# SyncE waits for one key block before it issues the rest of the opening's loads

## The diff under test

SyncE issues the loads in the same order and of the same sizes. After x of stream 0 and the blocks 0, 2, 3 and 4 it waits until block 4 (key, pairs 1 to 3) has landed. Then it issues the other seven: block 5, x of stream 1, blocks 6 and 7, `w_out`, `small` and the rest of `const`. The two loads that ScalarE issues, and all the orders of work, stay.

```diff
             sp.dma_start(x[:, 0, :, :], a["x"][0].rearrange("(t p) d -> p t d", p=P)).then_inc(x_loaded[0], 16)
 
-            for i in (0, 2, 3, 4, 5):
+            for i in (0, 2, 3, 4):
                 cols = W_PARTS[i][1]
                 sp.dma_start(raw[:, cols], a["w_qkv"][:, cols]).then_inc(w_loaded[i], 16)
+            sp.wait_ge(w_loaded[4], 16)
+            cols = W_PARTS[5][1]
+            sp.dma_start(raw[:, cols], a["w_qkv"][:, cols]).then_inc(w_loaded[5], 16)
             sp.dma_start(x[:, 1, :, :], a["x"][1].rearrange("(t p) d -> p t d", p=P)).then_inc(x_loaded[1], 16)
             for i in (6, 7):
                 cols = W_PARTS[i][1]
```

## What the kernel has to compute

```python
x = x + _layernorm(_L0_attn_ref(_layernorm(x), w_qkv, w_out, b_out))
x = x + _layernorm(_L0_ffn_ref(...))    # 8 experts, top 2, and a shared one
x = x + _layernorm(_L1_attn_ref(...))   # gated linear attention
x = x + _layernorm(_L1_ffn_ref(...))    # 16 experts, top 2, and shared ones

def _L0_attn_ref(x, w_qkv, w_out, b_out):       # 16 heads of 64
    q, k, v = jnp.split(x @ w_qkv, 3, axis=-1)  # w_qkv is 128 x 3072
    q, k, v = (to_heads(q), to_heads(k), to_heads(v))
    dots = jnp.einsum('bhid,bhjd->bhij', q, k) * SCALE
    attn = jax.nn.softmax(dots, axis=-1)
    out = jnp.einsum('bhij,bhjd->bhid', attn, v)
    ...
    return out @ w_out + b_out
```

## The kernel as it stood

| | |
|---|---|
| time, median of 3 runs | 181.81 us (181.36 to 182.47) |
| time of the profiled execution | 181.2 us |
| its span, slowest core | 179.4 us (cores 178.6 to 179.4) |
| TensorE matmul busy | 166.2 us, 93% of the span |
| VectorE busy | 157.6 us, 88% |
| ScalarE busy | 118.0 us, 66% |
| GpSimd busy | 103.3 us, 58% |
| DMA in the chain that ended last | 4% of the span |
| bytes moved | 8.98 MB, mean 50 GB/s |

### Profiler output for the unedited kernel

How to read it: one execution, slowest core, us unless ns; L and a number is a source line. 1 busy time by engine, 2 the same in 40 slices (tenths; PEclk the granted TensorE clock), 3 DMA queues, 4 the chain that set the end, 5 groups by cost and what they waited for, 6 DMA issues and landing times.

```text
span 179.4 us, 4074 instructions; the slowest of 8 cores (178.6 to 179.4 us)
## 1 busy us (share of the span) xinstructions
PE 166.2 (93%) x1306; PEld 141.8 (79%) x1306; DVE 157.6 (88%) x492; ACT 118.0 (66%) x314; POOL 103.3 (58%) x137
## 2 busy tenths in 40 slices
PE   7789999999999999998999999999799898899980
PEld 6558868787798787797899999999557377889970
DVE  1389999989999999889669898999999969789995
ACT  2248999879958999993643464586123029999830
POOL 1227978987799756973436404760740724754761
PEclk9999999999999999999999999999999999999998
DMA  4896403034343001200000000000000000000002
GB/s 98 163 337 234 136 4 132 7 130 126 120 152 103 34 0 25 112 0 0 4 0 0 5 0 0 2 4 0 0 0 4 2 0 0 4 0 0 2 5 59
DMA packets 4165, 8.98 MB, mean 50 GB/s; under 512 B 432, under 2 KB 2096, under 8 KB 4144
## 3 DMA queue, kind: packets, MB, share of 16 engines
q1 hardware_dynamic: 3568, 8.45, 15.4%
q10 hardware_dynamic: 576, 0.26, 0.5%
HBM read 8.45 MB, written 0.26 MB: 49 GB/s over the span
## 4 chain that ended last, share of the span: by engine, by line
PE 70%; DVE 11%; ACT 5%; DMA 4%; issue 4%; POOL 2%; SPq 0%; POOLq 0%; DVEq 0%
PE bank L178 19%; PE bank L173 11%; PE bank L574 9%; PE bank L561 8%; PE bank L543 7%; PE bank L661 5%; DMA raw<-in_w_qkv 4%; PE bank L669 3%; PE bank L717 2%; ACT b_part L1091 1%; DVE stats L1556 1%; ACT L1081 1%; ACT silu L1081 1%; DVE kv L1929 1%; PE bank L647 1%
## 5 line engine op out<-in xcount | busy, mean ns | idle before, releaser
L1405 POOL TENSOR_SCALAR probs<-probs,inv_sum 128x256 f32<-128x256 f32 x60 | 31.2, 537 | 9.0 <-DVE inv_sum L1677 9.0
L173 PE MATMUL bank<-yT_hi,up_hi 128*128 128x256 f32 x108 | 31.6, 293 | 0.9 <-DVE h L1853 0.7
L1043 ACT ACTIVATE probs<-bank,neg_max 128x256 f32<-128x256 f32 x64 | 30.1, 487 | 3.2 <-DVE neg_max L1672 2.9
L178 PE MATMUL bank<-yT_lo,up_hi 128*128 128x256 f32 x108 | 30.2, 280 | 0.6 <-DVE yT_lo L1586 0.6
L178 PE MATMUL bank<-yT_hi,up_lo 128*128 128x256 f32 x108 | 30.1, 279 | 0.0
L1424 POOL TENSOR_TENSOR hw_lo<-h,hw_hi 128x512 fp32r<-128x512 f32 (+1 forms) x16 | 18.1, 1144 | 10.8 <-ACT hw_hi L1156 7.0
L173 PEld LDWEIGHTS bank<-yT_hi,up_hi 128*128 128x128 f32 x108 | 20.3, 188 | 2.2 <-DVE h L1853 0.9
L1672 DVE TENSOR_REDUCE neg_max<-bank 128x2 f32<-128x512 f32 x32 | 21.4, 676 | 0.0
L178 PEld LDWEIGHTS bank<-yT_lo,up_hi 128*128 128x128 f32 x108 | 20.3, 188 | 0.8 <-DVE yT_lo L1586 0.8
L178 PEld LDWEIGHTS bank<-yT_hi,up_lo 128*128 128x128 f32 x108 | 20.3, 188 | 0.0
L1379 POOL TENSOR_TENSOR rstd_branch<-var_eps,const 128x2 f32<-128x2 f32 x8 | 6.2, 776 | 22.7 <-DVE var_eps L1565 22.7
(11 more groups left out here) (218 smaller groups left out, 501.8 us busy)
## 6 DMA issues: line engine op xcount, KB each, us to landing
raw<-in_w SPq DMA_DIRECT2D x9, 576.0 KB, 4.0
raw<-in_w_qkv SPq DMA_DIRECT2D x4, 256.0 KB, 8.2
raw<-in_w_out SPq DMA_DIRECT2D x1, 512.0 KB, 8.5
small<-in_small SPq DMA_DIRECT2D x1, 431.0 KB, 8.6
raw<-in_w_qkv SPq DMA_DIRECT2D x2, 192.0 KB, 8.0
const<-in_const SPq DMA_DIRECT2D x1, 269.0 KB, 8.6
x<-in_x SPq DMA_DIRECT2D x2, 128.0 KB, 5.6
out<-x SPq DMA_DIRECT2D x2, 64.0 KB, 1.6
```

The costliest lines, as they stand in the source:

```text
L173: pe.matmul(out, wh, xh, start=start, stop=False)
L178: ins = pe.matmul(out, lhs, rhs, start=False, stop=(stop and i == 1))
L1043: ins = act.activation(probs[:, u % 4, q * N:(q + 1) * N], at("score", u)[:, q * N:(q + 1) * N], ACT.Exp, bias=neg_max[:, u % 4, q:q + 1], ...
L1405: ins = pool.tensor_scalar(v, v, inv_sum[:, u % 4, q:q + 1], 1.0, ALU.mult, ALU.mult)
```

## Forecast, written ahead of the run

Transfers were taken to bound the opening up to 9.6 us, with TensorE busy nearly without a gap from about 15 us. 181.8 minus 0.5 gave 181.3 us, range 180.5 to 183.4 us.

## On the chip

Change in run time: +1.9%.

The changed kernel takes 185.24 us (median of 6 runs), the kernel before 181.78 us (6 runs beside it): a ratio of 1.0186, 95% interval 1.0156 to 1.0217. One of the six runs, 203.91 us, had one die at a granted clock of 0.82 and is not in the ratio. The profiled execution took 185.74 us, with spans of 180.2 to 184.0 us; before it was 181.2 us and 178.6 to 179.4 us. So the cores did not only get slower, they also drew apart.

What follows compares the result with a forecast made beforehand.

Steps and rivals of the forecast that it cites:

- holding back later loads lets the first blocks land sooner: Opening loads: with later loads held back, 640 KB of value, query and key blocks all land by about 7.5 us.
- the end of ScalarE's wait of 0.6 us for the first value block is a gain of 0.5 us: ScalarE before its split at 9.64 us: the 0.6 us wait goes, counted as 0.5 us off 181.8.
- the last query block lands 3.4 to 4.2 us after its issue: Third load behind SyncE's wait: issued near 8.4 us, it arrives at 11.8 to 12.6; ScalarE wants it at 12.82 less 0.6.
- ScalarE's slack takes up what is late: ScalarE before the key-query copy at 13.94 us: its wait of 0.50 us absorbs the last query block's lateness.
- SyncE's halt has no price of its own: SyncE halts after five loads until the second key block lands, then issues seven; the sum charges nothing for the halt.
- The path to the slower side, 183.5 us: Transfers strictly in order: last query block lands at 15.0, copy 1.7 us late, 183.5 us; slower by over 1%: chance 0.13.

## Looking back

### Why the prediction of 181.3 us was wrong

The main cause of the slowdown: the wait puts the load of the last query block (block 6, pairs 4 to 7) behind it, that block lands at 14.0 to 16.7 us instead of 11.6 to 12.7, and ScalarE, in its fixed order, splits it into its high and low part before it copies the second pair's queries and keys. On the slowest core of the profiled executions that copy started at 17.29 us instead of 13.94, 3.35 us later, and a fall of TensorE's clock added about 1.2 us to that: the span grew by 4.6 us, from 179.4 to 184.0. With block 6 alone issued ahead of the same wait the kernel took 183.77 us, with block 6 and the last key block (block 7) ahead of it 181.69, with the wait as changed 185.24 and before 181.78. The 1.9 us that block 7 costs when it alone is left behind the wait had no term in the prediction either.

- **That holding back later loads lets the first blocks land sooner: right, but less than predicted.** I had the second key block, for which SyncE waits, landing by about 7.5 us, though 4.7 us and 2 us of transfer give 6.7; the rest had no reason. It landed at 8.0 to 9.1, against 8.9 to 10.7 before. I had put the low rate of 150 GB/s at 7 us down to SyncE, which was still issuing. But the rate of 360 GB/s at 10 us before was not to be had in the first 8 us, also with SyncE halted and nothing queued behind: on the slowest core of the changed kernel, core 5, it was 149 GB/s at 5 us and 107 at 7. On core 5 the kernel before, with SyncE issuing until 8 us, moved 219 to 238 GB/s at 5 to 8 us.
- **That the end of ScalarE's wait of 0.6 us for the first value block is a gain of 0.5 us: not seen.** The wait was on one core of eight in the trace of before; the others split the block as soon as ScalarE was free. On the slowest core of the changed kernel the split started at 9.62, before at 9.64.
- **That the last query block lands 3.4 to 4.2 us after its issue: the step that failed.** The 3.4 was taken from a 64 KB load at the very start; the 4.2 had no row behind it. The block, of 256 KB, was issued at 8.8 to 10.0 us instead of 8.4 and needed 5.2 to 6.8 us. On the slowest core that made 16.7 us instead of 11.8 to 12.6. Only the first two loads behind the wait were quick (2.7 to 3.7 us); the third was slow, and so was another block put third. With block 6 put first it landed after 2.6 to 3.6 us, and the second half of the values (block 5), then third, took 4.8 to 7.2 us and landed at up to 17.1; that kernel took 184.15 us. The loads from `w_out` on are only 0.8 us of it: with them held back until block 6 was there, the kernel still took 184.74 us. The Trainium skill, in "DMA: Bandwidth & Descriptors", section "Anatomy of one DMA — SWDGE (gpsimd) path", fits a single transfer on GpSimd's path as about 2.0 us plus its bytes at 436 GB/s; an estimate from that page, carried over to SyncE's loads, is 2.6 us for 256 KB. The trace comes near it for block 5 on an empty queue (2.9 us) and not for block 6 behind it (6.8 us).
- **That ScalarE's slack takes up what is late: right in kind, far too small.** It had about 0.5 us of slack there; for block 6 it waited 1.0 to 3.6 us, by core, and only the first 0.5 us of that was free.
- **That SyncE's halt has no price of its own, which the prediction took for granted: right.** With the wait moved behind block 7, so that only what is wanted late is held back, the kernel took 181.79 us, a ratio of 0.9994. With blocks 6 and 7 ahead of the wait `w_out` landed at 17.3 to 18.1 us, nearly as late as in the changed kernel (17.7 to 19.8), and the time was 181.69 us.
- **The path to the slower side, 183.5 us: the right block and the right engine, too small.** It had the transfers strictly in order, with nothing gained by holding loads back, and the block at 15.0. That this lies inside the 14.0 to 16.7 measured is luck, as two errors cancel: the issue came earlier than feared (9.95 against 11.6 on the slowest core) and the landing took twice as long (6.8 against 3.4). And a term was missing: TensorE's clock. On the four cores where TensorE had stood idle for 2.4 to 2.9 us, the granted clock then fell to 0.50, the 1.2 GHz level, for some microseconds of full work, and these cores needed 166.6 to 166.7 us from the copy to the end instead of 165.5 to 165.7. The same 24 matmuls behind the copy took 2.81 us on core 5, mostly at the lower clock, and 1.89 us on core 1 at the higher. The slowest core, at 184.0 us, is one of them. The Trainium skill, in "TensorE: Matmul & The Clock Gate", section "What's actually happening", calls the lower clock the default, which activity releases; the trace agrees, 0.50 at 21 us with TensorE busy for the whole microsecond, and 1.00 again by 24 us.

That it is the order of the engines, and not a need of TensorE, which hands the late block on: with the loads as changed, but the splits of blocks 6 and 7 moved behind the copies of pairs 2 to 4, the kernel took 183.12 us, and how late the blocks landed (block 7 at 15.9 to 18.3 us) no longer showed in the span of any core of the profiled execution. Not settled is why transfers run slowly after a restart: in the changed kernel they moved 90 to 131 GB/s at 12 to 15 us, where the kernel before, without the pause, moved 300 to 364 GB/s at 9 to 12 us.

### What to carry to other kernels

Before a wait goes into an issuing queue, list every load behind it with the time at which its first reader wants it, and check not the load next to the wait but the earliest wanted one; here it was the third behind, with 0.5 us of slack. Don't price its landing by a small load on an empty queue: here that said 3.4 us, and the third load behind the wait took 5.2 to 6.8. And where an engine works in a fixed order, a split placed early for data that is wanted late makes all the work behind it as late as the data.

### What the runs showed of the hardware that I had not expected

- Transfers started slowly twice. On its slowest core the kernel before moved about 150 GB/s at 5 to 8 us (another core 219 to 238) and 300 to 364 GB/s at 9 to 12 us. After the queue had run empty (0 GB/s at 9 us) the changed kernel moved 221 GB/s, then 90 at 12 us, and reached 319 only at 17 us. In the packet records of the changed kernel's core 5 three in four of the 2,048-byte packets at 13 to 16 us still took about 84 ns, but one in eight took 480 ns or more; at 10 us in the kernel before 98 in a hundred took 84 ns.
- The pause drew the cores apart: the spans of one execution lay within 0.8 us before and within 3.8 us after, as block 6 landed at 14.0 us on one core and at 16.7 on another.
- The length of a gap alone does not tell whether TensorE's clock falls. In the changed kernel it fell on the four cores with gaps of 2.4 to 2.9 us and not on one with 1.9; with block 6 alone ahead of the wait it fell on one core after 1.5 us.
- The 16 parts of one load end far apart. Before, the first part of the first value block was there at 5.1 us on core 6 and the last at 9.6. A wait for the whole load is a wait for its slowest part.
